# Nearly every low half of h moves from GpSimd to VectorE in a two-layer kernel

## The diff under test

The tuple LOW_DVE names the places in a tile whose low half VectorE makes. Before, it held 13 of the 39 places; now it holds all but the last one.

```diff
-LOW_DVE = (0, 1, 2, 6, 8, 14, 15, 21, 22, 31, 32, 34, 37)
+LOW_DVE = tuple(range(38))
```

## What the kernel has to compute

```python
x = x + L0_ffn(L0_cond(x, ...), ...)
h = x
g = einsum('bsd,edf->ebsf', h, Wg)                  # E = 8 experts, F = 512
u = einsum('bsd,edf->ebsf', h, Wu)
expert_outs = einsum('ebsf,efd->ebsd', silu(g) * u, Wd)
expert_output = einsum('be,ebsd->bsd', gating_probs, expert_outs)
shared = einsum('bsf,fd->bsd', silu(h @ Sg) * (h @ Su), Sd)
y = (1.0 - sg) * expert_output + sg * shared
gate, up = einsum('bsd,hd->bsh', y, wg), einsum('bsd,hd->bsh', y, wu)   # 384 wide
x = x + einsum('bsh,dh->bsd', silu(gate) * up, wd)
```

## The kernel as it stood

| | |
|---|---|
| time, median of 3 runs | 475.62 us |
| the profiled execution: its own time | 478.59 us |
| the profiled execution: span of its instructions | 476.8 us |
| TensorE busy with matmuls | 429.5 us (90%) |
| VectorE busy | 307.2 us (64%) |
| ScalarE busy | 286.5 us (60%) |
| GpSimd busy | 204.3 us (43%) |
| mean granted TensorE clock | 0.957 of full |

### Its profile

One profiled execution on the slowest core, in us unless ns is written; L12 is line 12 of the kernel. 1 busy time (PEld: TensorE's weight loads), 2 busy tenths in 40 slices (PEclk: granted clock), 3 DMA queues, 4 the chain that ended last, 5 costly groups with the idle time before them and its releaser, 6 DMA issues.

```text
span 476.8 us, 6130 instructions
## 1 busy us (share of the span) xinstructions
PE 429.5 (90%) x1934; PEld 317.8 (67%) x1934; DVE 307.2 (64%) x627; ACT 286.5 (60%) x489; POOL 204.3 (43%) x219
## 2 busy tenths in 40 slices
PE   5974688989978999999989999999899999999996
PEld 2632455856745667867667767867567788888885
DVE  3589459477787457477876566576866565454643
ACT  5267664767878355566677555466677565555542
POOL 8021097467584343245443533335443434436330
PEclk9986599899999899999989999999989999999998
DMA  8331022012000000000000000000000000000001
GB/s 245 112 111 67 22 67 89 22 26 64 1 0 1 23 1 0 1 23 1 1 0 1 23 1 0 3 22 1 1 0 2 0 1 1 1 0 0 2 0 46
DMA packets 14768, 11.73 MB, mean 25 GB/s; under 512 B 1424, under 2 KB 11920, under 8 KB 14736
## 3 DMA queue, kind: packets, MB, share of 16 engines
q1 hardware_dynamic: 14496, 11.32, 7.9%
q10 hardware_dynamic: 240, 0.02, 0.0%
HBM read 10.28 MB, written 1.05 MB: 24 GB/s over the span
## 4 chain that ended last, share of the span: by engine, by line
PE 53%; DVE 12%; ACT 11%; issue 7%; DVEq 0%; ACTq 0%
PE down_ps L1129 6%; PE down_ps L1131 6%; PE down_ps L1130 6%; PE gate_ps L1129 6%; PE up_ps L1129 5%; PE up_ps L1131 5%; PE up_ps L1130 5%; PE gate_ps L1131 5%; PE gate_ps L1130 5%; DVE silu L928 3%; ACT h_hi L625 2%; ACT silu L631 2%; DVE lnx L847 1%; DVE hid L894 1%; ACT L631 1%
## 5 line engine op out<-in xcount | busy, mean ns | idle before, releaser
L532 POOL TENSOR_TENSOR h_lo<-silu,h_hi 128x512 fp32r<-128x512 f32 x102 | 134.3, 1318 | 164.5 <-ACT h_hi L625 164.3
L625 ACT ACTIVATE h_hi<-silu 128x512 fp32r<-128x512 f32 x156 | 98.4, 631 | 118.9 <-DVE silu L928 117.3
L928 DVE TENSOR_TENSOR silu<-silu,up_ps 128x512 f32<-128x512 f32 x156 | 106.6, 684 | 97.0 <-PE up_ps L1131 63.8
L631 ACT ACTIVATE silu<-gate_ps 128x512 f32<-128x512 f32 x156 | 91.6, 587 | 27.2 <-PE gate_ps L1131 19.4
L1129 PE MATMUL up_ps<-xT_hi,wx_hi 128*128 128x512 f32 x144 | 60.5, 420 | 8.9 <-DVE silu L928 8.9
L1129 PE MATMUL gate_ps<-xT_hi,wx_hi 128*128 128x512 f32 x140 | 62.4, 446 | 5.6 <-ACT silu L631 5.6
L922 DVE TENSOR_TENSOR h_lo<-silu,h_hi 128x512 fp32r<-128x512 f32 x54 | 39.8, 737 | 37.1 <-ACT h_hi L625 37.1
L1129 PE MATMUL down_ps<-h_hi,wx_hi 128*128 128x512 f32 x144 | 58.2, 404 | 0.0
L1130 PE MATMUL up_ps<-xT_lo,wx_hi 128*128 128x512 f32 x144 | 58.1, 404 | 0.0
L1131 PE MATMUL up_ps<-xT_hi,wx_lo 128*128 128x512 f32 x144 | 58.0, 403 | 0.0
L1130 PE MATMUL down_ps<-h_lo,wx_hi 128*128 128x512 f32 x144 | 57.4, 399 | 0.0
(11 more groups left out here) (205 smaller groups left out, 652.7 us busy)
## 6 DMA issues: line engine op xcount, KB each, us to landing
stage<-in_L_cond_Wg SPq DMA_DIRECT2D x8, 256.0 KB, 3.3
stage<-in_L_cond_Wu SPq DMA_DIRECT2D x8, 256.0 KB, 2.7
stage<-in_L_cond_Wd SPq DMA_DIRECT2D x8, 256.0 KB, 2.9
xin<-in_x SPq DMA_DIRECT2D x4, 256.0 KB, 2.9
out<-x_all SPq DMA_DIRECT2D x4, 256.0 KB, 2.3
x_all<-in_L_ffn_w SPq DMA_DIRECT2D x2, 256.0 KB, 3.4
b_bc<-in_L_ffn_b SPq DMA_DIRECT2D x1, 256.0 KB, 5.0
g_bc<-in_L_ffn_ln_g SPq DMA_DIRECT2D x1, 256.0 KB, 5.5
```

The costliest lines, as they stand in the source:

```text
L532: pool.tensor_tensor(h_lo[:, g % RING, :], prod[:, g % 3, :], h_hi[:, g % RING, :].bitcast(F32), ALU.subtract).then_inc(lo_pool_ok, 1)
L625: act.activation(h_hi[:, g % RING, :], prod[:, g % 3, :], ACT.Copy).then_inc(hi_ok, 1)
L631: act.activation(silu[:, g % 3, :], gate_ps[:, g % 2, :], ACT.Silu).then_inc(silu_ok, 1)
L928: dve.tensor_tensor(prod[:, g % 3, :], silu[:, g % 3, :], up_ps[:, g % 2, :], ALU.mult)\
```

## Forecast, written ahead of the run

After 360 us TensorE bounds; beside layer 0 the bound alternates between engines, with TensorE and VectorE both busy. Sum: 22 - 9 - 6 = +7 us, about 482 us, between 468 and 494.

## On the chip

Slower: a run takes 1.2% more time than it did.

The kernel after took 481.86 us (median of 10 runs, 481.43 to 484.35) against 476.76 us before (475.35 to 479.31): a ratio of 1.0121, 95% interval 1.0100 to 1.0143, so 5.1 to 5.8 us slower. The profiled execution after has a span of 479.9 us, the one before had 476.8, but its own time of 478.59 us lay 1.8 us above the median of its kernel. So the traces are used for where time goes and the ratios for how much.

What follows compares the result with a forecast made beforehand.

Steps and rivals of the forecast that it cites:

- The price, 22 - 9 = 13 us: Beside layer 0: some 36 low halves add 0.61 us each, 22 us, of which 9 go into VectorE's waits for TensorE.
- the full places: Beside layer 0: some 36 of 73 moved low halves stand in slots full of VectorE work, each adding 0.61 us.
- The relief, 6 us: VectorE beside layer 0: a quiet GpSimd ends collisions, 2 us a tile, 6 us for three tiles.
- The last tile, 0 to 1 us: Last tile, TensorE bounds: 25 moved low halves cost about nothing, at most 1 us where mixture work falls in.
- The wait for the high half: VectorE's order in every chunk: product, wait, low half, next product; where it already stood, products start 1.99 us apart.
- The other side, 469 us: Collisions cost more than counted, tile 0 above all, and most low halves fit waits: 469 us; faster by over 1% 0.27.

## Looking back

### Why the prediction was right

The forecast was 482 us. It set a price, what the 98 low halves cost in VectorE's order (22 us, of which 9 vanish in waits), against a relief, what VectorE's other work gains when GpSimd falls quiet (6 us). The kernel took 481.86 us, and both terms were measured. A place, below, is a chunk's position in its tile of 36 or 39 chunks; the product is VectorE's multiplication in each chunk, and the interval between two products is the time that a chunk takes. The high half is the product's rounded copy, which ScalarE makes; the low half is what it leaves of the product.

**Main cause.** The change is slower because the 98 low halves cost 12.7 us in VectorE's order, and GpSimd's quiet gives back only 7.0. The net loss is made at places 23 to 30 of tiles 0 to 2, beside layer 0's second norm. Their low halves moved alone (with the last tile's, which cost nothing) made the kernel 1.0151 times as long, 7.2 us (4.3 to 10.1); all other moves together made it 0.9969 times as long, 1.5 us shorter (0 to 3.0). From the product of place 22 to that of place 33 tile 1 took 28.17 us before, 29.18 after, 29.17 with these moves alone and 28.17 with all others alone.

What sets these places apart is the missing relief more than a higher price. With the 98 low halves made by no engine tile 1 took 27.64 us there: a relief of 0.53 us and a price of 1.54, 0.19 a low half. The rest of the tile took 77.80 us before, 75.33 without the low halves and 77.65 after: a relief of 2.47 and a price of 2.32, 0.14 a low half. In tile 0 places 22 to 33 got no relief at all: they took 28.15 us before and 29.91 without the low halves (see the last section).

**The price, 22 - 9 = 13 us.** With the 98 low halves made by no engine the kernel took 0.9854 of before, and with them on VectorE 1.0121: the difference is 12.7 us for 71 us of work. The sum was right, in part by luck. The forecast counted 36 low halves that meet a full VectorE and add 0.61 us each, 22 us, let 9 of it vanish in VectorE's waits for TensorE, and put the other 37 beside layer 0 at nothing. Against the run without these low halves, the intervals in tiles 0 to 2 of the kernel after (tile 0 from its chunk 9 on) show 21 that rise by 0.54 us or more, and these make 14 us, without the one at a lower clock. Smaller rises, mostly of 0.1 to 0.5 us, add 7 us, and 8 us are given back in intervals that shrink. So the full places were counted too high by about as much as the small rises that had been left out.

At the full places, moreover, what took the low halves up was the wait for ScalarE's silu, not one for TensorE. VectorE's timeline there before, then after (start us, us, instruction, count, idle before):

```profile
239.00 0.68 DVE L928 TENSOR_TENSOR silu<-silu,up_ps 128x512 f32<-128x512 f32 x1
239.60 0.75 DVE L886 SCALAR_TENSOR_TENSOR hid<-hid,mv,g_bc 128x512 f32<-128x512 f32 x1
241.61 0.69 DVE L928 TENSOR_TENSOR silu<-silu,up_ps 128x512 f32<-128x512 f32 x1 [1.27 <-ACT silu L631]
...
244.13 0.68 DVE L928 TENSOR_TENSOR silu<-silu,up_ps 128x512 f32<-128x512 f32 x1
```

```profile
240.30 0.68 DVE L928 TENSOR_TENSOR silu<-silu,up_ps 128x512 f32<-128x512 f32 x1
240.89 0.74 DVE L886 SCALAR_TENSOR_TENSOR hid<-hid,mv,g_bc 128x512 f32<-128x512 f32 x1
241.83 0.69 DVE L922 TENSOR_TENSOR h_lo<-silu,h_hi 128x512 fp32r<-128x512 f32 x1 [0.19 <-ACT h_hi L625]
242.44 0.68 DVE L928 TENSOR_TENSOR silu<-silu,up_ps 128x512 f32<-128x512 f32 x1
...
244.91 0.68 DVE L922 TENSOR_TENSOR h_lo<-silu,h_hi 128x512 fp32r<-128x512 f32 x1
245.51 0.68 DVE L928 TENSOR_TENSOR silu<-silu,up_ps 128x512 f32<-128x512 f32 x1
```

Two chunks took 5.13 us before (239.00 to 244.13) and take 5.21 after (240.30 to 245.51). The two low halves, some 1.2 us, replaced a wait of 1.27 us: the pair had been ScalarE's, and is now VectorE's. More shows at the place before these pairs: the product of place 24 came 2.71 us after the one before it, and now comes 3.31 us after it.

**The relief, 6 us.** Measured 7.0 us (4.3 to 9.6). The forecast took it from one step, four operations of 128x128 that fell from 3.03 to 1.14 us; two more gave way in tile 1, a scan and one step of the second norm. Their lines before, each behind GpSimd's instruction that began just ahead of it, then after:

```profile
180.58 1.37 POOL L532 TENSOR_TENSOR h_lo<-silu,h_hi 128x512 fp32r<-128x512 f32 x1 [1.73 <-ACT h_hi L625]
180.79 1.70 DVE L782 TENSOR_TENSOR_SCAN smax<-hid 2x256 f32<-2x256 f32 x1
...
236.13 1.19 POOL L513 TENSOR_TENSOR xin<-xin,b_bc 128x512 f32<-128x512 f32 x1
236.33 1.54 DVE L894 SCALAR_TENSOR_TENSOR hid<-hid,a,be_bc 128x512 f32<-128x512 f32 x1
```

```profile
181.44 0.66 DVE L782 TENSOR_TENSOR_SCAN smax<-hid 2x256 f32<-2x256 f32 x1
...
237.82 0.74 DVE L894 SCALAR_TENSOR_TENSOR hid<-hid,a,be_bc 128x512 f32<-128x512 f32 x1
```

The scan had met a low half, the norm's step one of GpSimd's steps of layer 0, which ran right behind a low half. That it is a collision and not a wait for the low halves is borne out by the run in which GpSimd subtracted constants that nobody reads: it was about 18 us slower than the kernel after, and VectorE was busy for 23.1 us longer with the same instructions. Which of GpSimd's instructions it met there, the constants or small steps that came later for them, was not separated.

**The last tile, 0 to 1 us.** The forecast let the 25 low halves moved in the last tile cost about nothing, since TensorE bounds there. That was right: from its first product to the three last chunks the tile takes 85.21 us, with 13 of its low halves on VectorE as with 38. Products with a low half between them can come 1.98 us apart, and in this tile most come 2.10 us apart with TensorE busy all the time (20.00 of 20.00 us from 400 us on).

**The wait for the high half.** The forecast spoke of it as part of VectorE's order, and a rival explanation is that this wait is the price. With the low half behind the next product the wait fell from 53.7 to 2.1 us, and the kernel became 1.9% slower than the change, not faster; but that order also made ScalarE later. The kernel after itself shows that the wait is not the price: in tile 1 the eight intervals that rise by 0.54 to 0.60 us have no wait before their low half, and four low halves with a wait of 0.70 us lengthen theirs by 0.12 or 0.13.

**The other side, 469 us.** The forecast named this as the strongest other outcome: collisions that cost more than 6 us, and low halves that mostly fit into waits. The collisions cost 7.0, but the low halves cost 12.7. A time near 469 came only with the 98 low halves left out: 0.9854 of before, 469.8 us beside its 476.76.

### What to carry to other kernels

Work that moves to a busier engine is priced place by place: for each place, which engine sets the distance to the next, how much the receiving engine waits there, and what the quiet of the giving engine returns there. Here 24 of the 98 moves made the net loss, while the others paid for themselves, at much the same price, by the collisions that they ended; the busy shares (64% and 43%) tell nothing of it. A helper whose results nobody waits for can still cost time, since its instructions hold up those of the engine beside it.

### What the runs showed of the hardware

In these traces a VectorE instruction that reads two SBUF tiles stands still while GpSimd runs one that does the same. In tile 0 of the kernel after, GpSimd and VectorE:

```profile
129.07 1.27 POOL L473 TENSOR_TENSOR wx_lo<-stage,wx_hi 128x512 fp32r<-128x512 f32 x1 [2.89 <-ACT wx_hi L563]
136.46 1.30 POOL L473 TENSOR_TENSOR wx_lo<-stage,wx_hi 128x512 fp32r<-128x512 f32 x1 [6.12 <-ACT wx_hi L563]
```

```profile
129.36 1.53 DVE L922 TENSOR_TENSOR h_lo<-silu,h_hi 128x512 fp32r<-128x512 f32 x1
...
136.62 1.69 DVE L894 SCALAR_TENSOR_TENSOR hid<-hid,a,be_bc 128x512 f32<-128x512 f32 x1
```

The low half that began 0.29 us after GpSimd's took 1.53 us where 0.68 is usual, and ended 0.55 us after GpSimd's end; the norm's step took 1.69 for 0.74. The product, which reads one tile of SBUF and one of PSUM, had a mean of 684 ns before and 682 after. The Trainium skill, page "SBUF — State Buffer", section "SBUF: two separate sides", says that VectorE, in an instruction with two SBUF inputs, and GpSimd share a port pair that the one that starts first holds for its whole instruction; the durations above agree. The Trainium skill, page "GPSIMD Engine Reference", section "Key points", puts VectorE at about twice GpSimd's speed in elementwise work; here the low half took 1318 ns on GpSimd and 725 on VectorE.

What had not been expected is that a relieved GpSimd can disturb VectorE more at one place. In tile 0 it splits weights as well. Before, such a split in GpSimd's timeline began after the norm's step (137.84 us, 0.79 us long), and it was GpSimd that was held up:

```profile
138.03 1.75 POOL L473 TENSOR_TENSOR wx_lo<-stage,wx_hi 128x512 fp32r<-128x512 f32 x1
```

After, without low halves ahead of it, it began 0.16 us before the norm's step (136.46 and 136.62), and VectorE was held up. With the 98 low halves left out, and nothing put on VectorE for them, places 22 to 33 of tile 0 also took 29.91 us instead of 28.15, and a split met a norm's step there too (L480 and L901 of that run are L473 and L894):

```profile
133.96 1.30 POOL L480 TENSOR_TENSOR wx_lo<-stage,wx_hi 128x512 fp32r<-128x512 f32 x1 [4.86 <-ACT wx_hi L570]
```

```profile
134.00 1.80 DVE L901 SCALAR_TENSOR_TENSOR hid<-hid,a,be_bc 128x512 f32<-128x512 f32 x1
```

Of the 3.1 us that the change loses there, 1.8 come by that run from GpSimd's quiet alone.
